# Gather addresses computed per quad, and destination one-hots compared on VectorE, in an edge-tiled graph kernel

### Which function is being tuned?

```python
def rgcn_conv(x, src, dst, edge_type, W, root, bias):
    x_src = x[src]
    msg = jnp.zeros((src.shape[0], W.shape[2]), x.dtype)
    for r in range(NUM_RELATIONS):
        msg = msg + jnp.where((edge_type == r)[:, None], x_src @ W[r], jnp.zeros((), x.dtype))
    cnt = jnp.zeros((num_nodes, NUM_RELATIONS), x.dtype).at[dst, edge_type].add(1.0)
    norm = 1.0 / jnp.maximum(cnt[dst, edge_type], 1.0)
    agg = jax.ops.segment_sum(msg * norm[:, None], dst, num_segments=num_nodes)
    return agg + x @ root + bias
...
h = jax.nn.relu(rgcn_conv(embed, src, dst, edge_type, W1, root1, b1))
h = rgcn_conv(h, src, dst, edge_type, W2, root2, b2)
```

### Which lines change?

The destination one-hots are no longer turned by TensorE and copied by ScalarE: VectorE compares the destinations of the edges, which it has in edge order, with an iota and writes `dst_hot` in f32 at the start of each half (12 x 128 and 13 x 128 elements per partition). The broadcast load of the destination row (`row_dst`), the comparison into `dst_T` and its PSUM bank go away. ScalarE keeps only the copy of `lo_hot` in phase 0, and has no copy of one-hots in phase 1. The feature table is three tensors (`part_n`) in place of one. The addresses of a quad's windows are lowered to registers ahead of the waits and of the quad's products, and so are the addresses of the 25 counting products, which now run within the first scatter half, after tile 5; a group's 25 block registers are loaded at once and not in two halves. The gather uses two PSUM banks in place of three.

```diff
...
         agg3 = agg[:, :].rearrange("p (b f) -> p b f", f=F)
-        big = sb("big", [P, 12100])
+        big = sb("big", [P, 9600])
+        part_n = [sb(f"part_n{k}", [P, D, NBS], bf16) for k in range(3)]
         work = sb("work", [P, 7070])
...
         lo_stage = xx_both[:, 0:SLOTS // 2].bitcast(bf16)
-        dst_stage = node_buf[:, 0:SLOTS // 2].bitcast(bf16)
         turned_i = key_i.rearrange("p (j g) -> p g j", g=NG)
...
         carve = carver(big)
-        row_lo, row_dst = (carve(SLOTS, dt=bf16) for _ in range(2))
+        row_lo = carve(SLOTS, dt=bf16)
         lo_T = [carve(SLOTS, dt=bf16) for _ in range(2)]
-        dst_T = [carve(SLOTS, dt=bf16) for _ in range(2)]
-        parts_n = carve(3, D, NBS, dt=bf16)
         carve = carver(work)
...
 
-        ps_rows, ps_dst, ps_lo, ps_sum_r, ps_shift, ps_src = bank[0:3], bank[3], bank[4], bank[5], bank[6], bank[7]
+        ps_rows, ps_lo, ps_sum_r, ps_shift, ps_src = bank[0:2], bank[4], bank[5], bank[6], bank[7]
         ps_aT = [bank[0:2], bank[2:4]]
...
             sp.dma_start(lo_table, lo_stage).then_inc(s_tables, 16)
-            sp.wait_ge(s_stage, 3)
-            sp.dma_start(dst_table, dst_stage).then_inc(s_tables, 16)
 
...
             with sp.If(fast == 1):
-                sp.wait_ge(s_tables, 48)
+                sp.wait_ge(s_tables, 32)
                 for phase in range(2):
...
                         sp.wait_ge(rl[0]["hotT"], NG + 1)
-                        sp.wait_ge(rl[0]["tr"], NQ * NG + 2 * NQ)
+                        sp.wait_ge(rl[0]["rows"], NQ * NG + 2 * NQ)
                     else:
...
                                      ).then_inc(s["row"], 16)
-                        sp.dma_start(row_dst, dst_table[bass.ds(g, 1), :].rearrange("o e -> (o e)").partition_broadcast(P)
-                                     ).then_inc(s["row"], 16)
-                        sp.wait_ge(s["tr"], NQ * g + NQ)
+                        sp.wait_ge(s["rows"], NQ * g + NQ)
                         sp.dma_start(blk_row[b][0:1, 0:TG], block_table[bass.ds(g, 1), 0:TG]).then_inc(s["blk"][b], 16)
...
                 ch.do(V.memset(bank[7][:, 0:NBS], 0.0))
-                ch.do(V.memset(parts_n[:, :, :, NB:NBS], 0.0))
+                for k in range(3):
+                    ch.do(V.memset(part_n[k][:, :, NB:NBS], 0.0))
                 ch.wait()
...
 
-                in_parts(v, [parts_n[:, k, :, 0:NB].rearrange("p d b -> p b d") for k in range(3)], rest_n)
+                in_parts(v, [t[:, :, 0:NB].rearrange("p d b -> p b d") for t in part_n], rest_n)
                 ch.wait()
...
 
-                    dve.wait_ge(s["row"], 32 * g + 32)
+                    dve.wait_ge(s["row"], 16 * g + 16)
                     dve.sem_inc(s_tick, 1)
 
-                    dve.wait_ge(s["tr"], NQ * g + NQ)
+                    dve.wait_ge(s["rows" if phase else "tr"], NQ * g + NQ)
                     dve.sem_inc(s_tick, 1)
-                    ch.do(V.tensor_scalar(lo_T[b], row_lo, row_of[:, 0:1], None, ALU.is_equal))
-                    V.tensor_scalar(dst_T[b], row_dst, row_of[:, 1:2], None, ALU.is_equal).then_inc(s["hotT"], 1)
+                    V.tensor_scalar(lo_T[b], row_lo, row_of[:, 0:1], None, ALU.is_equal).then_inc(s["hotT"], 1)
 
...
                     ch.do(one_hot(typ_hot, e_typ[:, g, a:c], n, R, iota_r[:, :]))
+                    ch.do(one_hot(dst_hot[:, a:c, :], e_dst[:, g, a:c], n, W, iota_d[:, :]))
                     if u == 0:
...
                         m = qc - qa
-                        dve.wait_ge(s["rows"], NQ * g + (q + 1))
+                        dve.wait_ge(s["rows"], NQ * g + (2 * NQ + q + 1))
                         ch.wait(1)
-                        V.tensor_tensor(picked[q % 3][:, 0:m], ps_rows[q % 3][:, 0:m * SPAN * D].rearrange(
+                        V.tensor_tensor(picked[q % 3][:, 0:m], ps_rows[q % 2][:, 0:m * SPAN * D].rearrange(
                             "p (j d s) -> p j d s", s=SPAN, d=D),
...
                     for u in range(2):
-
-                        act.wait_ge(s["agg"], 2 * g + (u + 1))
-                        act.sem_inc(s_tick, 1)
-                        for q in HALVES[u]:
-                            a, c = QUADS[q]
-                            act.wait_ge(s["tr"], NQ * g + (2 * NQ + q + 1))
+                        if phase == 0:
+
+                            act.wait_ge(s["agg"], 2 * g + (u + 1))
                             act.sem_inc(s_tick, 1)
-                            if phase == 0:
-                                ch.do(A.copy(lo_hot[:, a:c, :].rearrange("p j e -> p (j e)"), ps_lo[:, 0:(c - a) * P]))
-                            A.copy(dst_hot[:, a:c, :].rearrange("p j e -> p (j e)"), ps_dst[:, 0:(c - a) * P]).then_inc(s["trc"], 1)
+                            for q in HALVES[u]:
+                                a, c = QUADS[q]
+                                act.wait_ge(s["tr"], NQ * g + (2 * NQ + q + 1))
+                                act.sem_inc(s_tick, 1)
+                                A.copy(lo_hot[:, a:c, :].rearrange("p j e -> p (j e)"), ps_lo[:, 0:(c - a) * P]).then_inc(s["ltrc"], 1)
                         if u == 0 and not first:
...
 
-                def gather(g, b, h, u):
-                    regs = []
-                    if u == 0:
-                        wait(s["hotT"], g + 2)
-                        wait(s["blk"][b], 16 * h + 16)
-                    first = HTILES[u][0]
-                    regs = first_blocks(b, *HTILES[u])
+                def gather(g, b, h, u, regs):
                     for q in HALVES[u]:
...
 
-                        wait(s["rowsfree"], NQ * g + (q + 5 if q > 2 else (7, 5, 6)[q]))
+                        window = [[t[:, :, bass.ds(regs[j], SPAN)] for t in part_n] for j in range(a, c)]
+                        for j in range(c - a):
+                            for k in range(3):
+                                pe.lower_ap(window[j][k])
+                        if q == 0:
+                            wait(s["hotT"], g + 2)
+
+                        wait(s["rowsfree"], NQ * g + (q + 6 if q > 1 else (7, 6)[q]))
                         for j in range(a, c):
                             for k in range(3):
-                                last = mm(ps_rows[q % 3][:, (j - a) * SPAN * D:(j - a + 1) * SPAN * D].rearrange("p (d s) -> p d s", d=D),
-                                          lo_T[b][:, j * P:(j + 1) * P], parts_n[:, k, :, bass.ds(regs[j - first], SPAN)],
-                                          start=k == 0, stop=k == 2)
+                                last = mm(ps_rows[q % 2][:, (j - a) * SPAN * D:(j - a + 1) * SPAN * D].rearrange("p (d s) -> p d s", d=D),
+                                          lo_T[b][:, j * P:(j + 1) * P], window[j - a][k], start=k == 0, stop=k == 2)
                         last.then_inc(s["rows"], 1)
-
-                        wait(s["trc"], NQ * g + (q + 1))
-                        for j in range(a, c):
-                            if phase == 0:
-                                mm(ps_lo[:, (j - a) * P:(j - a + 1) * P], lo_T[b][:, j * P:(j + 1) * P], ident_b[:, :],
-                                   start=True, stop=True)
-                            last = mm(ps_dst[:, (j - a) * P:(j - a + 1) * P], dst_T[b][:, j * P:(j + 1) * P], ident_b[:, :],
-                                      start=True, stop=True)
-                        last.then_inc(s["tr"], 1)
-                    return regs
+                        if phase == 0:
+
+                            wait(s["ltrc"], NQ * g + (q + 1))
+                            for j in range(a, c):
+                                last = mm(ps_lo[:, (j - a) * P:(j - a + 1) * P], lo_T[b][:, j * P:(j + 1) * P], ident_b[:, :],
+                                          start=True, stop=True)
+                            last.then_inc(s["tr"], 1)
 
...
                     a, c = HTILES[u]
+
+                    columns = [ps_src[:, bass.ds(r, SPAN)] for r in regs]
+                    for o in columns:
+                        pe.lower_ap(o)
                     wait(s["typx"], 2 * g + (u + 1))
-                    wait(s["trc"], NQ * g + (HALVES[u][-1] + 2))
                     if u == 0:
...
                     for j in range(a, c):
+                        if regs and j == 6:
+                            wait(s["ltrc"], NQ * g + (NQ + 1))
+                            for i in range(TG):
+                                mm(columns[i], lo_hot[:, i, :], blk7_b[b][:, i, :], start=False, stop=True, skip_group_check=True)
                         last = mm(ps_sum_r[:, 0:cols], dst_hot[:, j, :], typ_x[:, j, 0:cols], start=j == 0, stop=j == TG - 1)
-                    if regs:
-                        wait(s["trc"], NQ * g + (NQ + 1))
-                        for j in range(TG):
-                            last = mm(ps_src[:, bass.ds(regs[j], SPAN)], lo_hot[:, j, :], blk7_b[b][:, j, :],
```

(22 more changed lines are left out.)

### What does the profiler show before the change?

The page is one execution under the profiler, slowest core; times in us unless marked ns, Lnnn a source line. Parts: engine busy times, 40 slices in busy tenths (PEclk is TensorE's granted clock), DMA queues, the critical chain, the costliest instruction groups (busy, mean ns, idle before and its releaser), DMA issues.

```text
span 11308.6 us, 276063 instructions
## 1 busy us (share of the span) xinstructions
PE 9209.2 (81%) x87990; PEld 7896.1 (70%) x87990; DVE 7654.7 (68%) x13703; ACT 4258.6 (38%) x9438; POOL 3947.2 (35%) x3353
## 2 busy tenths in 40 slices
PE   0588888888888999999996778888888888788876
PEld 0577777777777777777775666776767766676665
DVE  9655555555556777777775576776777777677766
ACT  0122233222232222222221555555555555555554
POOL 0000000000000000000000777777777777777774
PEclk9888888888888999999996677777776677777776
DMA  1111111111111222222222111111111111111110
GB/s 35 58 70 70 70 70 69 65 69 70 70 70 59 81 81 83 85 81 82 86 81 45 18 17 17 17 17 17 17 17 17 17 17 17 17 17 17 17 17 12
DMA packets 271532, 522.13 MB, mean 46 GB/s; under 512 B 153460, under 2 KB 204660, under 8 KB 271092
## 3 DMA queue, kind: packets, MB, share of 16 engines
q1 hardware_dynamic: 169076, 442.54, 11.3%
q0 software_dynamic: 102400, 78.85, 4.6%
HBM read 508.57 MB, written 12.56 MB: 46 GB/s over the span
## 4 chain that ended last, share of the span: by engine, by line
PE 47%; POOL 27%; issue 14%; ACT 5%; DVE 4%; DMA 1%; POOLq 0%; DVEq 0%; ACTq 0%; SPq 0%
PE bank L1439 17%; PE bank L1462 15%; POOL work L483 14%; POOL xx_both L483 13%; PE bank L1449 5%; PE bank L1447 3%; ACT work L1266 2%; PE bank L1476 2%; PE bank L1466 1%; PE bank L1678 1%; DVE work L642 1%; DVE work L643 1%; ACT big L1312 1%; PE bank L1655 1%; ACT work L1337 1%
## 5 line engine op out<-in xcount | busy, mean ns | idle before, releaser
L1439 PE MATMUL bank<-big 128*128 x19200 | 2363.9, 238 | 305.0 <-issue 297.9
L1439 PEld LDWEIGHTS bank<-big 128*128 128x128 bf16 x19200 | 1782.9, 101 | 821.4 <-issue 421.9
L483 POOL DMA_INDIRECT xx_both<-x_table,idx x1600 | 1958.9, 1224 | 519.4 <-issue 460.4
L483 POOL DMA_INDIRECT work<-x_table,idx x1600 | 1931.1, 1207 | 518.5 <-issue 463.5
L879 DVE TENSOR_TENSOR node_buf<-bank,node_buf 128x448 f32<-128x448 f32 (+1 forms) x1792 | 1027.3, 573 | 1385.4 <-PE bank L1439 1334.1
L1462 PE MATMUL bank<-work 128*128 128x136 f32 (+1 forms) x12800 | 1720.2, 296 | 8.6 <-issue 0.4
L1678 PE MATMUL bank<-big 128*128 128x112 f32 x6400 | 1355.8, 387 | 428.9 <-DVE agg L1173 381.1
L1462 PEld LDWEIGHTS bank<-work 128*128 128x128 f32 x12800 | 1648.6, 207 | 36.4 <-issue 25.3
L1678 PEld LDWEIGHTS bank<-big 128*128 128x128 f32 x6400 | 1233.8, 291 | 554.6 <-issue 548.1
L1266 ACT COPY work<-bank 128x512 f32<-128x512 f32 (+1 forms) x1792 | 973.2, 543 | 1651.5 <-PE bank L1449 1651.5
L1265 ACT CAST xx_both<-bank 128x512 bf16<-128x512 f32 (+1 forms) x896 | 484.2, 540 | 1866.1 <-PE bank L1449 1866.1
(11 more groups left out here) (221 smaller groups left out, 12448.7 us busy)
## 6 DMA issues: line engine op xcount, KB each, us to landing
big<-lo_table SPq DMA_DIRECT2D x256, 800.0 KB, 4.4
big<-dst_table SPq DMA_DIRECT2D x256, 800.0 KB, 5.9
xx_both<-x_table,idx POOLq DMA_INDIRECT x1600
work<-x_table,idx POOLq DMA_INDIRECT x1600
node_buf<-win_table SPq DMA_DIRECT2D x128, 36.0 KB
blk_row<-block_table SPq DMA_DIRECT2D x256, 0.1 KB
sums<-agg SPq DMA_DIRECT2D x5, 792.0 KB
win_table<-big SPq DMA_DIRECT2D x1, 3528.0 KB, 31.5
```

The lines of the kernel that those rows point to most:

```text
L483: return pool.indirect_dma_start(out=to, out_offset=None, in_=table, in_offset=bass.IndirectOffsetOnAxis(ap=at, axis=0))
L1439: last = mm(ps_rows[q % 3][:, (j - a) * SPAN * D:(j - a + 1) * SPAN * D].rearrange("p (d s) -> p d s", d=D), lo_T[b][:, j * P:(j + 1) * P] ...
```

### What were the times without the change?

| | |
|---|---|
| median of 3 executions | 11304.62 us (11300.15 to 11330.28) |
| the profiled execution: time, span | 11310.51 us, 11308.6 us |
| TensorE (PE) matmuls, busy | 9209.2 us (81%) |
| TensorE weight loads (PEld), busy | 7896.1 us (70%) |
| VectorE (DVE), busy | 7654.7 us (68%) |
| ScalarE (ACT), busy | 4258.6 us (38%) |
| GpSimd (POOL), busy | 3947.2 us (35%) |
| phase 0 of the convolutions | 384 to 3446 us of the span |
| phase 1 of the convolutions | ends at about 6050 us of the span |
| the gather's products (L1439) | 19200, 2363.9 us busy |

### What was expected?

TensorE was taken to bound both convolutions, with VectorE the bound of phase 1 after the change. Savings of 256 us in phase 1 and 384 us in phase 0 sum to 640 us: 10,665 us, range 10,410 to 10,920.

### Faster or slower?

The edit saved 5.4% of the run time.

The changed kernel takes 10694.87 us (median of 4 executions, 10691.83 to 10733.7), beside 11317.45 us (11300.15 to 11346.73) for the kernel before: a ratio of 0.9455, 95% interval 0.9424 to 0.9487. That is 622.6 us less. The profiled execution has a span of 10689.9 us.

The account below looks back on a forecast made before the run.

Parts of the forecast that it names:

- TensorE bounds both phases before: Both convolutions: TensorE was said to be the bound, busy 2297.88 of 2700 us in phase 0, 2113.31 of 2200 in phase 1.
- Addresses: a part of their cost is hidden, about 1 us a group: Gather products in phase 1: lowering their addresses ahead should hide part of the cost, perhaps 1 us a group.
- the pace of 136 ns a product: Gather in phase 1: products come 136 ns apart, taken as the pace of the sequencer with its address instruction.
- One-hots: 2.5 us a group in phase 1, 2.9 us in phase 0, for 2.6 us more on VectorE: Turned one-hots and their waits leave TensorE; VectorE gains two comparisons, loses one, going from 14.1 to 16.7 us a group.
- the strongest way to a slower kernel: Head of each half: with two banks TensorE stands still for all 3.65 us of comparisons, about 11,550 us; slower 0.03.
- VectorE becomes the bound in phase 1, 17.8 us a group: Phase 1: VectorE's 16.7 us plus waits for scatter and gather give 17.8 us a group, saving 256 us over 128 groups.
- Phase 0, 20.9 us a group: Phase 0: a group falls from 23.9 to 20.9 us, 3.0 us less, 384 us in all.
- smaller terms: Phase 0: about 1.4 us turning, most of 1.5 us waiting for ScalarE, less of 1.8 us issue, against 25 exposed addresses.
- Nothing after phase 1 changes: Everything behind phase 1: no change in time was forecast.

### Why the prediction's total was right, and where its steps were wrong

The prediction said 10,665 us (10,410 to 10,920), 640 us less than before; measured were 10,695 us and 622.6 us less. The main cause of the measured outcome is the sum of two savings on TensorE, less the price of a PSUM bank. With three banks kept, packed addresses and moved one-hots together take 1,052 us off (11,323 to 10,271 us); the third bank, which the change took away as well, is worth 424 us (10,695 against 10,271 us). The one-hots' saving contains that of the feature table in three tensors and of the moved counting products, which no run separates. The two savings do not stand alone with two banks: there the one-hots without the addresses made the kernel slower than before (11,389 us), and the addresses without the one-hots gave 438 us.

That the total came so near is partly luck. Phase 0 gave 316 us where 384 us were forecast, and phase 1 itself 280 us where 256 us were forecast. The node stage between them took 32 us more and the part behind phase 1 took 51 us less, and both stood at nothing in the forecast.

- **TensorE bounds both phases before.** Right for phase 1, where it was busy for 96%. Phase 0 was only near it: TensorE was busy for 85%, and with the packed addresses alone, three banks kept, phase 0 gave no more than 64 us, because the copies of ScalarE then held the quads up.
- **Addresses: a part of their cost is hidden, about 1 us a group.** This step failed, and the term was too small for phase 0. The prediction took the pace of 136 ns a product as the sequencer's and expected only the placing ahead of the waits to help. But lowered together, 75 address instructions of 46 ns became 19 of 74 ns, and 24 products then ran in 1.65 us, 69 ns each. With this part alone and three banks the kernel took 539 us less: 476 us in phase 1 itself, 3.7 us a group, and 64 us in phase 0. There the two copies of ScalarE and the identity products kept the quads at 1.95 us, and the f32 scatter was busy for 1066.7 us instead of 819.5 us, at a lower clock. Put on top of the moved one-hots, with three banks, it gave 275 us in phase 0, 2.1 us a group, and 124 us in phase 1, 1.0 us a group, since VectorE was near its bound by then. So the size was right for phase 1 as it stood in the sum. For phase 0 the prediction had only 0.1 us (3.0 less 2.9 us for the one-hots), as it set the addresses of the counting products against the gain. In fact these were packed as well, and with the one-hots moved and three banks packing took the counting products from 207.7 to 103.7 us busy. Packing and place share the effect: with the one-hots moved and two banks, packing gave 376 us and the place ahead of the wait 318 us.
- **One-hots: 2.5 us a group in phase 1, 2.9 us in phase 0, for 2.6 us more on VectorE.** In size right for phase 0, where with three banks they alone gave 384 us, 3.0 us a group. In phase 1 they gave 228 us, 1.8 us a group, for there VectorE soon has no time left (it was busy for 91%). Not all of that is the one-hots: with the table in three tensors the gather's products, an address instruction for each as before, were busy for 2077.4 us instead of 2363.9 us. And it was true with three banks only, and the change has two.
- **Two banks in place of three: only the strongest way to a slower kernel.** This is the step that failed most. It was set as all or nothing, with a price of 3.65 us a group, and left out of the sum. It is a real part of the outcome: 424 us, of which 343 us in phase 0 (2.7 us a group) and 72 us in phase 1; with the one-hots alone it is 707 us and turns a gain of 639 us into a loss of 65 us. The comparisons stand at the head of each half. TensorE fills both banks and then waits 1.95 us (phase 0) or 2.98 us (phase 1) for VectorE to finish comparing and empty one. Over a group these waits came to 2.1 and 4.2 us, so in phase 1 TensorE did stand still as long as the prediction feared. That did not cost 3.65 us, since most of it lay beside VectorE's own work, which bounds that phase.
- **The clock was not in the sum.** After a wait of 1.95 us for a bank the granted clock was 0.50, so 1.2 GHz, and twelve f32 products of the scatter took 3.06 us. With the third bank back they took 2.37 us at 0.67, and with an address for each product besides, 1.55 us at 1.00, 2.4 GHz. In phase 0 the third bank took 179 us off the waits for a bank (274.1 to 95.0 us) and 175 us off the busy time of the scatter and of the products that move the sums (1185.0 to 1009.6 us), so there the wait was paid twice. Together this is about the 343 us, since the other terms nearly cancel. In phase 1 it took nothing off these products. The wait for a bank is not the only way to the low clock: the packed addresses with turned one-hots and three banks had 3.06 us at 0.50 in the same place. From before to after, the scatter and the moves took 269 us more of busy time for the same work. With three banks they still took 137 us more, and how much of it is lost time, beside VectorE's work, stays open.
- **VectorE becomes the bound in phase 1, 17.8 us a group.** Right: 17.6 us, with VectorE busy for 93%. Given three banks the group went down to 17.05 us only, at 95%. The three parts add up to the 2.2 us that a group lost: 1.8 us for the one-hots, 1.0 us for the addresses on top, less 0.6 us for the bank.
- **Phase 0, 20.9 us a group.** Measured 21.4 us, near by cancellation: 3.0 us for the one-hots and 2.1 us for the addresses, less 2.7 us for the bank, where the prediction had some 3 us from smaller terms and nothing for the bank. Without the bank's loss it would have been 18.7 us (2398 us for 128 groups).
- **Between the phases: at nothing in the sum.** The prediction did not name the node stage. It took 109 us instead of 77 us, and in it the granted clock was 0.54 instead of 0.91. It was as long in all the other changed kernels; why the clock stays low there is open.
- **Nothing after phase 1 changes.** In the profiled executions the rest took 5263 us before and 5212 us after. The same stretch took 5211 to 5255 us in the other kernels, where its instructions are the same too. About 50 us of the measured gain is thus not shown to come from any part of the change; why this stretch varies stays open.

### What carries over to other kernels?

When work moves from one engine to another, look where in the order of the receiving engine it lands and what the giving engine needs from it meanwhile: a long operation at the head of a stage wants as many buffers ahead of it as the producer fills in that time, and a change that adds such an operation is the wrong moment to take a buffer away. Where products with run-time addresses come at a constant pace slower than the same products do from a full queue, count the address instructions: computing several addresses in one place cut their number fourfold here, and ahead of a wait they were also hidden. Before calling a part of a change good or bad, try it both with and without the resource that another part of it takes: here the kernel with the one-hots moved and its addresses not packed took 639 us less than before with three banks, and 65 us more with two.

### What did the runs show of the hardware?

- A wait of TensorE can be paid twice. A wait of 1.95 us ahead of short bursts was followed by a scatter at a granted clock of 0.50, and twelve f32 products took 3.06 us; with a third bank they took 2.37 us at 0.67. The same 3.06 us at 0.50 came behind shorter waits, of 1.23 and 0.72 us, where the gather's products were short as well.
- Twelve gather products with 112 columns and an address instruction for each took 1.63 us with addresses of 46 ns and 1.51 us with addresses of 32 to 37 ns. That is 136 and 126 ns each, and some 127 and 117 ns from start to start. With the addresses computed ahead, 24 took 1.65 us, some 62 ns from start to start.
- A bf16 product of 128 columns with a new weight load each time came every 55 ns (the identity products of the kernel before in phase 0 start at 2011.75, 2011.80, 2011.86 and 2011.91 us). The Trainium skill, "TensorE: Matmul & The Clock Gate", section on the back-to-back issue gap, gives N / 2.4 + 2.5 ns at the full clock for the gap between isolated products, an estimate of 55.8 ns for 128 columns, and about 81 ns for a sustained stream of weight loads and products. In this run of eight, with a weight load for each, the trace agrees with the first and not with the second.
